# Attention scores and max pass as 64-row products in the two halves of TensorE's array

### Which function is being tuned?

```python
# B=16, S=1024, D=256, 16 heads of 16
Q, K, V = split_heads(x @ Wq.T + bq), split_heads(x @ Wk.T + bk), split_heads(x @ Wv.T + bv)
Q, K = _rope(Q, pos), _rope(K, pos)
scores = jnp.einsum('bhqd,bhkd->bhqk', Q, K) * scale
scores = jnp.where(causal, scores, NEG_INF)
weights = jax.nn.softmax(scores, axis=-1)
attn = jnp.einsum('bhqk,bhkd->bhqd', weights, V)
...
x = x + 0.5 * _L0_ffn_ref(_layernorm(x)) ; x = x + _L0_attn_ref(_layernorm(x)) ; x = x + 0.5 * _L0_ffn_ref(_layernorm(x))
```

### What does the change do?

- The operands of four heads become those of two pairs: heads 0 and 1 lie in rows 0 to 63, heads 2 and 3 in rows 64 to 127. Of the four combinations of high and low parts three are kept (48 rows), then come the two rows of maxima. Score and max products now read 64 rows instead of 128 and 126, each in its half.
- The heads are taken in the order 0, 2, 1, 3, and the query and key tiles in a mixed order of sizes, in the max pass and the scores.
- The order strings change: products with V stand mostly in twos. The turned maxima no longer use the banks of the max pass but those of the scores, and have a letter of their own (t).
- Five operand buffers instead of three, loaded one group earlier; GpSimd fills the whole operands first and zeroes 32 rows of each half again for a later use. The loads of a group go from 5 to 8 and those of maxima from 2 to 4.
- V of the first batch is loaded during stage a, instead of after all its stores.

```diff
-QK_ROWS = 4 * DK
-MAX_ROWS = P - 2
-BUFFERS = 3
+PAIR = P // 2
+PAIRS = HG // 2
+HEADS = (0, 2, 1, 3)
+QK_ROWS = 3 * DK
+BUFFERS = 5
...
+QUERY_TILES = (0, 3, 1, 2)
 def tile_place(t):
     j, t = divmod(t, HALF)
-    return t // (KT // 2), j * (KT // 2) + t % (KT // 2)
+    return HEADS[t % HG], j * (KT // 2) + QUERY_TILES[t // HG]
...
+def half_of(head):
+    return slice(head // PAIRS * PAIR, (head // PAIRS + 1) * PAIR)
...
+KEY_TILES = ((0, 3, 1, 2), (0, 7, 1, 6, 2, 5, 4, 3))
...
-FIRST = ("swmsmmswssmmosssmmmssswsssmmssmmmmwmwmowmsmsmsmsms"
-         "mmsmsmswssmmswsmssmswssmsmwsmssmsssmssmswsmssmwssm")
-STEADY = ("sssmwwosmsmsssmsswsssmmsmswmsmowmmmwmsmsmsmmssms"
-          "mmsmswsssmmwssmsmswsmmssswmssmsssmssmswssmsmswsm")
+FIRST = ("mssmssmmmmwsmsswsmsosswwtsmmmmsmsssmmmmwwmmsmsmsmm"
+         "ssmmsssmossswsmssmssssmmsstwwssmmsswwssmmswsmssmss")
+STEADY = ("mssmsssmsmswwtsmsmsmommmssmmswwsmssmmmmmsssmwsmms"
+          "wssomsmsswtssmmswssmssmsswsssmsmswsssmwsssmmwsmss")
...
     def sp_step_a(self, sp, u):
...
         if u == 2:
-            sp.wait_ge(self.b.rows_set[0], 1)
             self.sp_load_qk(sp, 0)
+            self.sp_load_v(sp, 0)
...
+    def pe_wait_small_bank(self, pe, *piece):
+        s = self.b
+        place = s.place_of[piece]
+        if place == 0:
+            pe.wait_ge(self.a.v_out, 2 * UNITS)
+            pe.wait_ge(self.a.acc_set, 2 * UNITS)
+        if place >= 3:
+            kind, n = s.small[place - 3]
+            pe.wait_ge(s.exps if kind == "score" else s.m_out, n + 1)
...
     def sp_load_qk(self, sp, g):
-        heads = slice(hg * HG, (hg + 1) * HG)
-        for dst, src in ((m.Q[n][0:2 * DK], both_q), (m.Q[n][2 * DK:4 * DK], both_q), (m.K[n][0:2 * DK], both_k),
-                         (m.K[n][2 * DK:3 * DK], k[1]), (m.K[n][3 * DK:4 * DK], k[0])):
-            sp.dma_start(dst.bitcast(F32), src).then_inc(s.qk_loaded[n], 16)
+        sp.wait_ge(s.rows_set[n], g // BUFFERS + 1)
+        for member in range(2):
+            heads, at = slice(hg * HG + member * PAIRS, hg * HG + (member + 1) * PAIRS), member * PAIR
+            for dst, src in ((m.Q[n][at:at + 2 * DK], both_q), (m.Q[n][at + 2 * DK:at + 3 * DK], q[0]),
+                             (m.K[n][at:at + DK], k[0]), (m.K[n][at + DK:at + 3 * DK], both_k)):
+                sp.dma_start(dst.bitcast(F32), src).then_inc(s.qk_loaded[n], 16)
...
-        if 0 < g < ALL_GROUPS - 2:
-            sp.wait_ge(s.exps, (g * s.R) * HG)
-            self.sp_load_qk(sp, g + 2)
+        if g < ALL_GROUPS - 3:
+            self.sp_load_qk(sp, g + 3)
...
     def pool_rows(self, pool, own, n):
-        own.done(pool.memset(self.mem.Q[n][QK_ROWS:P].bitcast(F32), 0.0))
-        pool.memset(self.mem.K[n][QK_ROWS:P].bitcast(F32), 1.0).then_inc(self.b.rows_set[n], 1)
+        own.done(pool.memset(self.mem.Q[n][:].bitcast(F32), 0.0))
+        own.done(pool.memset(self.mem.K[n][:].bitcast(F32), 1.0))
...
+    def pool_rows_again(self, pool, own, g):
+        s, Q = self.b, self.mem.Q[g % BUFFERS]
+        pool.wait_ge(s.exps, (g + 1) * s.R * HG)
+        pool.wait_ge(s.kept, (g + 1) * s.diag + s.diag // 2)
+        for at in (PAIR // 2, PAIR + PAIR // 2):
+            own.done(pool.memset(Q[at:at + PAIR // 2].bitcast(F32), 0.0))
...
     def pe_max(self, pe, g, item):
-            ins = pe.matmul(s.psM[:, to:to + cols], m.Q[n][0:MAX_ROWS, item // HALF, h, qt % 4 * P:(qt % 4 + 1) * P],
-                            m.K[n][0:MAX_ROWS, h, c:c + cols], start=True, stop=True)
+            ins = pe.matmul(s.psM[:, to:to + cols], m.Q[n][half_of(h), item // HALF, h % PAIRS, qt % 4 * P:(qt % 4 + 1) * P],
+                            m.K[n][half_of(h), h % PAIRS, c:c + cols], start=True, stop=True)
...
     def pe_score(self, pe, g, r, h):
-        pe.matmul(s.psS[row % 3][:, c:512], K[:, h, kt * P:(kt + 1) * P],
-                  Q[:, j, h, c:512], start=True, stop=True).then_inc(s.scores, 1)
+        head = HEADS[h]
+        pe.matmul(self.small_bank("score", row)[:, c:512], K[half_of(head), head % PAIRS, kt * P:(kt + 1) * P],
+                  Q[half_of(head), j, head % PAIRS, c:512], start=True, stop=True).then_inc(s.scores, 1)
...
-            sp.wait_ge(a.v_stored, 16 * UNITS)
-            self.sp_load_v(sp, 0)
```

More of the change, by code:

```diff
@@ L102, with max_column @@
 HALF = MT // 2
-ITEMS = [*range(HALF), "turn0", *range(HALF, MT), "turn1"]
-CARRY = 5
-FILL = 25
+CARRY = 4
+FILL = [*range(HALF), "turn", *range(HALF, MT - 2 * CARRY)]
+QUERY_TILES = (0, 3, 1, 2)
 def tile_place(t):
     j, t = divmod(t, HALF)
-    return t // (KT // 2), j * (KT // 2) + t % (KT // 2)
-def turned_half(item):
-    return {"turn0": 0, "turn1": 1}.get(item)
+    return HEADS[t % HG], j * (KT // 2) + QUERY_TILES[t // HG]
+def max_column(t):
+    h, qt = tile_place(t)
+    return t // HALF * HALF + h * (KT // 2) + qt % (KT // 2)
+def half_of(head):
+    return slice(head // PAIRS * PAIR, (head // PAIRS + 1) * PAIR)
 def max_ring():
[L122 to L125, removed]
+    ring, pos = [], 0
+    for item in range(MT):
+        size = 1 if tile_place(item)[1] < KT // 2 else 2
+        ring.append((pos, size))
         pos += size
-    assert all(p % size == 0 for p, size in ring.values())
+    assert all(p % size == 0 for p, size in ring)
     return ring, pos
+KEY_TILES = ((0, 3, 1, 2), (0, 7, 1, 6, 2, 5, 4, 3))
 def score_plan():
-    return [(j, kt, max(0, kt - 4 * j) * P, kt >= 4 * j) for j in range(2) for kt in range(4 * j + 4)]
-FIRST = ("swmsmmswssmmosssmmmssswsssmmssmmmmwmwmowmsmsmsmsms"
-         "mmsmsmswssmmswsmssmswssmsmwsmssmsssmssmswsmssmwssm")
-STEADY = ("sssmwwosmsmsssmsswsssmmsmswmsmowmmmwmsmsmsmmssms"
-          "mmsmswsssmmwssmsmswsmmssswmssmsssmssmswssmsmswsm")
-LAST = ("sswsmswosmmsssmswsssmwwsssssssssw"
+    return [(j, kt, max(0, kt - 4 * j) * P, kt >= 4 * j) for j in range(2) for kt in KEY_TILES[j]]
+FIRST = ("mssmssmmmmwsmsswsmsosswwtsmmmmsmsssmmmmwwmmsmsmsmm"
+         "ssmmsssmossswsmssmssssmmsstwwssmmsswwssmmswsmssmss")
+STEADY = ("mssmsssmsmswwtsmsmsmommmssmmswwsmssmmmmsssmwsmms"
+          "wssomsmsswtssmmswssmssmsswssmsmswsssmwsssmmwsmss")
+LAST = ("sswsmswosmmsssmswssstwwsssssssssw"
         "ossswsswsssssswsswssssssswsssssssw")
 def step_order(plan, g):
-    done = FILL if g == 0 else len(ITEMS) - CARRY
-    ahead = len(ITEMS) - CARRY if g + 1 < ALL_GROUPS else 0
+    done = len(FILL) - 1 if g == 0 else MT - CARRY
+    ahead = MT - CARRY if g + 1 < ALL_GROUPS else 0
     work = {"s": [("score", r, h) for r in range(len(plan)) for h in range(HG)],
@@ L154, in step_order @@
             "o": [("sums", 1, 1), ("sums", 0, 0)],
-            "m": [("max", 0, item) for item in ITEMS[done:]] + [("max", 1, item) for item in ITEMS[:ahead]]}
+            "t": [("turn", 0, 1)] + [("turn", 1, 0)] * (g + 1 < ALL_GROUPS),
+            "m": [("max", 0, item) for item in range(done, MT)] + [("max", 1, item) for item in range(ahead)]}
     order = [work[kind].pop(0) for kind in (FIRST if g == 0 else STEADY if g + 1 < ALL_GROUPS else LAST)]
@@ L240, in operands @@
         def operands(arena):
-            m.Q.append(arena.take(f"Qop{len(m.Q)}", [P, 2, HG, S // 2], FR))
-            m.K.append(arena.take(f"Kop{len(m.K)}", [P, HG, S], FR))
+            m.Q.append(arena.take(f"Qop{len(m.Q)}", [P, 2, PAIRS, S // 2], FR))
+            m.K.append(arena.take(f"Kop{len(m.K)}", [P, PAIRS, S], FR))
         at, b, c0 = (Arena(nc, keep.at) for _ in range(3))
@@ L248, in place @@
         operands(b)
+        m.Vraw = b.take("Vraw", [P, KT, D])
         c.xT = [turned_parts(c0, f"xTc{h}") for h in range(2)]
         c.odd, c.acc = ([token_tiles(c0, f"{n}{h}") for h in range(2)] for n in ("oddc", "accc"))
-        assert at.at <= b.at and c0.at <= b.at
-        at, b = Arena(nc, b.at), Arena(nc, b.at)
+        assert at.at <= c0.at and b.at <= c0.at
+        at, b = Arena(nc, c0.at), Arena(nc, c0.at)
         a.X = [token_tiles(at, f"Xa{h}") for h in range(2)]
@@ L256, in place @@
         a.odd, a.acc = [token_tiles(at, "odda0")], [token_tiles(at, "acca0")]
+        operands(b)
         operands(b)
@@ L292, in place @@
         m.O = [b.take(f"O{n}", [P, S]) for n in range(2)]
[L293 to L296, removed]
+        c.xn = token_tiles(b, "xnc")
+        assert b.at <= at.at
         psum = lambda n: self.ctx.enter_context(nc.psum_tensor(n, [P, BANKS, 512], F32))
@@ L973, in dve_step_a, with fill @@
             self.dve_combine(dve, s, own, u, 3, 1)
-    def fill(self, tail, step):
-        for place, item in enumerate(ITEMS[:FILL]):
+    def fill(self, tail, maximum, turn):
+        for place, item in enumerate(FILL):
             for stage, at in TAIL_AT.items():
@@ L980, in fill @@
                     tail[stage](UNITS - 1)
-            step(0, item)
+            if item == "turn":
+                turn(0, 0)
+            else:
+                maximum(0, item)
     def phase_b(self):
@@ L993, in phase_b @@
         s.orders = [step_order(s.plan, g) for g in range(ALL_GROUPS)]
```

(83 more changed lines are left out.)

6 lines of the change are left out of this document (3 added, 3 removed).

### What does the profiler show before the change?

How to read it: one execution, slowest core, us unless ns; L and a number is a source line. 1 busy time by engine, 2 the same in 40 slices (tenths; PEclk the granted TensorE clock), 3 DMA queues, 4 the chain that set the end, 5 groups by cost and what they waited for, 6 DMA issues and landing times.

```text
span 591.3 us, 8489 instructions; the slowest of 8 cores (588.3 to 591.3 us)
## 1 busy us (share of the span) xinstructions
PE 546.7 (92%) x2880; PEld 377.8 (64%) x2880; DVE 443.5 (75%) x1245; ACT 262.1 (44%) x593; POOL 182.3 (31%) x234
## 2 busy tenths in 40 slices
PE   1889899999796879999999999999999899999997
PEld 0668688888673445655565555655555578788885
DVE  4798897986879747867777787878762588878765
ACT  4431343313242346665666676776758531212100
POOL 7114354371875441302122121303022321401101
PEclk9999899999885768888888899999999999999999
DMA  7602015059588900170826235261410220201010
GB/s 204 180 33 71 2 43 172 19 160 177 163 181 192 207 10 2 43 121 2 166 69 126 39 71 95 46 119 22 125 39 6 57 75 1 71 2 35 2 45 28
DMA packets 27644, 47.60 MB, mean 81 GB/s; under 512 B 3848, under 2 KB 20080, under 8 KB 26064
## 3 DMA queue, kind: packets, MB, share of 16 engines
q1 hardware_dynamic: 27216, 46.95, 34.5%
q0 software_dynamic: 384, 0.10, 0.1%
HBM read 29.77 MB, written 16.91 MB: 79 GB/s over the span
## 4 chain that ended last, share of the span: by engine, by line
PE 78%; DVE 9%; DMA 4%; issue 3%; ACT 2%; SPq 2%; POOL 1%; POOLq 0%; DVEq 0%
PE ps_upper L476 19%; PE ps_upper L1267 15%; PE ps_lower L476 14%; PE ps_upper L1283 13%; PE ps_lower L1250 12%; DVE ps_lower L1147 2%; DMA Vraw<-v 2%; DMA Qop<-mT 1%; PE ps_upper L464 1%; PE ps_lower L464 1%; DMA rawE<-in_L_ffn_We_dram 1%; PE ps_lower L1359 1%; DVE part L878 1%; DVE rot L868 1%; DVE odda L616 1%
## 5 line engine op out<-in xcount | busy, mean ns | idle before, releaser
L1147 DVE CUSTOM_DVE_ANT_0 ps_lower<-ps_lower,mask 128x256 f32<-128x256 f32 (+7 forms) x256 | 188.5, 784 | 64.8 <-PE ps_lower L1250 62.9
L1211 ACT ACTIVATE W<-ps_upper 128x512 f32<-128x512 f32 (+3 forms) x384 | 165.3, 494 | 88.2 <-PE ps_upper L1267 85.1
L1267 PE MATMUL ps_upper<-Qop,Kop 128*128 128x512 f32 (+2 forms) x384 | 127.5, 398 | 4.5 <-DMA Qop<-mT 3.8
L1250 PE MATMUL ps_lower<-Kop,Qop 126*128 126x512 f32 (+2 forms) x384 | 123.5, 400 | 7.9 <-DVE mx L1147 6.5
L1267 PEld LDWEIGHTS ps_upper<-Qop,Kop 128*128 128x128 f32 x384 | 73.0, 205 | 66.3 <-ACT W L1211 49.6
L1128 POOL TENSOR_SCALAR_AFFINE_SELECT W<-W 128x512 f32<-128x512 f32 x64 | 40.6, 635 | 201.7 <-ACT W L1211 201.7
L1250 PEld LDWEIGHTS ps_lower<-Kop,Qop 126*128 126x128 f32 x384 | 75.0, 215 | 37.8 <-DVE mx L1147 24.8
L476 PE MATMUL ps_lower<-We,xTa 128*128 128x512 f32 x384 | 94.7, 401 | 0.0
L476 PE MATMUL ps_upper<-We,xTc 128*128 128x512 f32 x384 | 92.8, 398 | 0.0
L1283 PE MATMUL ps_upper<-W,V 128*32 128x512 f32 (+3 forms) x768 | 87.1, 536 | 1.5 <-POOL W L1128 1.4
L476 PEld LDWEIGHTS ps_lower<-We,xTa 128*128 128x128 f32 x384 | 72.6, 192 | 16.8
(11 more groups left out here) (139 smaller groups left out, 563.0 us busy)
## 6 DMA issues: line engine op xcount, KB each, us to landing
Qop<-q_split SPq DMA_DIRECT2D x16, 512.0 KB, 7.1
q_split<-part SPq DMA_DIRECT2D x16, 256.0 KB, 3.3
k_split<-part SPq DMA_DIRECT2D x16, 256.0 KB, 4.1
Kop<-k_split SPq DMA_DIRECT2D x8, 512.0 KB, 11.3
Kop<-k_split SPq DMA_DIRECT2D x16, 256.0 KB, 12.9
Xa<-in_L_attn_x_dram SPq DMA_DIRECT2D x4, 512.0 KB, 5.1
rawE<-in_L_ffn_We_dram SPq DMA_DIRECT2D x8, 256.0 KB, 6.3
x<-acca SPq DMA_DIRECT2D x4, 512.0 KB, 4.9
```

Of the source, the lines that this page charges most:

```text
L1147: dve.tensor_tensor_reduce(tile, tile, m.mask[:, S - w:S], 1.0, LOWEST, ALU.add, ALU.max, m.mx[:, item:item + 1]).then_inc(s.maxed, 1)
L1211: act.activation(m.W[r % SLOTS][:, h, c0:512], s.psS[(r * HG + h) % 3][:, c0:512], ACT.Exp, scale=float(DK) ** -0.5).then_inc(s.exps, 1)
L1250: ins = pe.matmul(s.psM[:, to:to + cols], m.Q[n][0:MAX_ROWS, item // HALF, h, qt % 4 * P:(qt % 4 + 1) * P], m.K[n][0:MAX_ROWS, h, c:c + co ...
L1267: pe.matmul(s.psS[row % 3][:, c:512], K[:, h, kt * P:(kt + 1) * P], Q[:, j, h, c:512], start=True, stop=True).then_inc(s.scores, 1)
```

### What were the times without the change?

| | before |
|---|---|
| median of 3 runs | 593.4 us (593.13 to 593.54) |
| profiled execution, its own time | 593.01 us |
| its span on the slowest core | 591.3 us (cores 588.3 to 591.3) |
| TensorE products busy | 546.7 us, 92% |
| VectorE | 443.5 us, 75% |
| ScalarE | 262.1 us, 44% |
| GpSimd | 182.3 us, 31% |
| mean granted clock | 0.93 |

### What did the forecast say?

The prediction took TensorE to bound attention before the change and VectorE to set the period after it. From 593.4 us it took 35 (seven groups), 2 (last group) and 6 (early V): about 550 us, 8 times in 10 between 530 and 577.

### Did it help?

New time over old: 0.9524, so faster.

| | before | after |
|---|---|---|
| median, same chip | 593.5 us (593.1 to 593.8) | 565.8 us (563.2 to 566.4) |
| profiled execution, its own time | 593.0 us | 565.7 us |
| span of the slowest core | 591.3 us | 564.0 us (cores 555.7 to 564.0) |
| TensorE busy | 546.7 us, 92% | 517.8 us, 92% |
| VectorE busy | 443.5 us | 439.2 us, 78% |

The ratio is 0.9524 (95% interval 0.9473 to 0.9574): 27.6 us faster.

The account below looks back on a forecast made before the run.

Parts of the forecast that it names:

- TensorE bounds the attention stage: Attention stage before the change: TensorE is the limit, busy 40.0 of 40 us from 240 to 280 us.
- A group takes 33 us, and the change takes 5 of it: Attention head groups: one takes about 33 us, set by TensorE; 28 us after, so 35 us less over seven groups.
- half the pairs side by side: Score and max products: if half the pairs overlap fully, a group loses 5 to 6 us; if all do, 10 us.
- VectorE then sets the period: Attention groups after the change: VectorE's 24 to 26 us of work sets the period, with some waits; 28 us taken.
- The early load of V, 6 us: Start of attention: V's 9.0 us load comes early; 6 us of it counted, since the load of maxima remains behind it.
- The last group saves 2 us: Last attention group: it has no max pass of a successor, so it saves only about 2 us.
- The way to the other side: Attention: halves don't overlap, switching row halves and column tiles costs TensorE about 1.5 us a group, 599 us; slower given 0.07.

### Why was the prediction right on the direction, and which steps missed?

The change made the kernel 27.6 us faster, 593.5 to 565.8 us, where 550 us was forecast (530 to 577). The main cause: score and max products of heads that lie in different 64-row halves of TensorE's array run at once, in an order that puts different halves next to each other. With every product in the same half and all else as in the changed kernel it took 613.6 us (603.7 to 621.4), part of it by a lower clock. On a core whose clock stayed at 1.00 a head group (four of the heads; attention goes through eight groups) took 30.5 us that way and 27.4 us with both halves, though the single score product of 512 columns lasted longer with both, 464 ns against 427. The original kernel's group takes 30.9 us at that clock, so 3.1 of the 3.5 us that a group saves at equal clock are the halves. The rest of the account: about 10 us more in groups that ran at a granted clock of 0.81 before, 3 us at the start, and 10 us lost at the end.

- **TensorE bounds the attention stage: right.** It was busy 34.46 of 34.46 us of an early group and 30.71 of 30.90 us of a late one.
- **A group takes 33 us, and the change takes 5 of it: the sum right by luck.** Seven groups went from 236.6 to 202.5 us, 4.9 a group, where 35 us in all were forecast. But 33 us was an average over two clocks: 34.5 us at 0.81 and 30.9 us at 1.00. At equal clock the change saves 3.5 us a group, an estimated 24 us; the other 10 came with the clock, which the sum did not hold. Why the changed kernel doesn't stand at 0.81 is open. The overlap alone, 3.1 us, was forecast at 5 to 6 with half the pairs side by side. By the string that sets the order, 53 of 85 neighbouring pairs of 64-row products are in different halves, so the forecast was too high for what a pair gives, not for how many there are.
- **VectorE then sets the period: wrong.** With VectorE's max pass reading half the columns, its work of a group fell from 24.3 to 15.7 us, the group took 26.5 us instead of 27.4, and TensorE was busy 26.1 of them. It still is TensorE.
- **The early load of V, 6 us: the right sign, the size high.** The second load of maxima of the first group starts 3.2 us earlier and lands 5.1 us earlier. With V loaded late again the kernel took 568.4 us, 3 to 6 us more. The prediction counted the wait alone. On the slowest core the clock was also lower with V late (0.50 against 0.71 from 190 to 220 us), and on a core whose chain did not pass through the load it cost nothing (557.0 us against 558.4 with V early).
- **The last group saves 2 us: wrong, and the largest miss.** From its second load of maxima to the end it takes 161.6 us instead of 151.6 on the slowest core. Ahead of that load TensorE has work for 3.77 of 5 us (4.46 before); 3 us behind its start the granted clock falls to 0.50, the lower level, and the 12 us behind it have a mean of 0.61 and hold 48 of TensorE's products instead of 80. Two loads of maxima instead of four, as many as in the original, left the clock as low (0.58), and the end as long (161.0 us). That products of 64 rows let the clock fall sooner fits a run of the original kernel with 64 of its rows, which stood at 0.50 through the whole stage, but the cause at this place was not isolated. These 12 us, the 10 lost and the 2 not saved, are most of the 16 between 550 and 565.8; the start, at 3.2 instead of 6, is 3 more.
- **The way to the other side,** that the halves do not overlap, switching costs 1.5 us a group, and the time is 599 us: the halves do overlap. With the products in one half the kernel took 604 to 621 us, on a chip where the original takes 581.2, but with its slow cores at a granted clock of 0.50 for long stretches. No run shows the 1.5 us: at full clock the group in one half took 30.5 us and the original's 30.9. The way that was left out is the order: set back to the old strings, it takes the kernel to 610.7 us. The prediction took from the order how many pairs differ in their half, and priced neither the waits nor the clock that hang on it.

The kernel with the old order shows why the halves alone are no gain. At full clock its group takes 32.05 us: TensorE stands without work for 2.7 us of it (0.8 in the changed kernel) and is busy for 29.3 (26.9). Fewer neighbours differ in their half (41 of 82), and TensorE changes more often between 64-row products and the others (26 times instead of 20). Which of the two makes the longer busy time was not isolated; nor was what its lower clock, 0.83 to 1.00 in its groups, comes from.

The Trainium skill, "TensorE: Matmul & The Clock Gate", Part 3 under Measured speedup vs the span model, gives 3.07 times for four row tiles that run at once. The traces here agree in kind: two row tiles do overlap, but a group of this kernel, whose products also wait for banks and take turns with those of V, shortens by 3.1 of 30.5 us.

### What carries over to other kernels?

Splitting TensorE's rows between heads paid here only with an order in which neighbours differ in their half and the sharing of banks adds little wait: the same operands in the old order cost 17 us instead of saving 27.6. Compare stretches at the same granted clock before pricing a change, and price the clock by itself; an average over 0.81 and 1.00 hid 10 us here. Look at the end of a stage by itself: here the last group handed 10 us back while the clock was low.

### What did the runs show of the hardware?

- **With half the rows, the original kernel stayed at the lower clock.** The original kernel with its score and max products cut from 128 and 126 rows to 64, one half, took 754.9 us: TensorE busy 270.1 of 270.1 us over five groups at a granted clock of 0.50, 54.0 us a group. Being busy without a gap did not bring the clock up. The Trainium skill, "TensorE: Matmul & The Clock Gate", Part 1 under What's actually happening, says that the gate follows how busy the engine has been. The run differs from it where busy is read as the share of time with a product under way: that was 100% at the lower level, and the measurement decides. What keeps the clock up isn't settled: in the changed kernel with all products in one half, also 64 rows, seven of eight cores ran at 0.99 or 1.00 from 265 to 395 us, four of them after a stretch at 0.50, and the eighth fell to 0.65 over a whole group. The two kernels differ in the order strings, the order of heads and tiles, the buffers, and what the 64 rows hold.
- **A third clock.** All eight cores of the original kernel stand at 0.81 from 225 to 320 us, and go to 1.00 later in the same work. A group of 30.9 us at 1.00 takes 34.5 us at 0.81, 12% more. The Trainium skill, "TensorE: Matmul & The Clock Gate", Part 1 under Seeing it yourself, tells of a limiter that takes a whole die to 13/16, 81.2%, once three of its cores run dense products. The level agrees with 0.81 and so does the whole die; the trace doesn't show why it ends near 330 us, and the changed kernel's cores have means of 0.97 to 1.00 from 225 to 330 us.
- **Chips differ.** The original kernel took 581.2 us on one chip, with core means of the granted clock from 0.971 to 0.979, and 593.3 on another, with 0.926 to 0.936. The changed kernel was timed on the second alone. With its maxima in two loads it took 563.2 us on the first, 3.2% or 18 us less than the original there. The parts found at equal clock (24 us in the groups, 3 at the start, 10 lost at the end) make an estimate of 17, so the gain is likely smaller on such a chip.
